# The copy of the transposed probabilities on ScalarE instead of VectorE, and the chunk loop written out

**Profile.** How to read it: one execution, slowest core, us unless ns; L and a number is a source line. 1 busy time by engine, 2 the same in 40 slices (tenths; PEclk the granted TensorE clock), 3 DMA queues, 4 the chain that set the end, 5 groups by cost and what they waited for, 6 DMA issues and landing times.

```text
span 1775.5 us, 19157 instructions
## 1 busy us (share of the span) xinstructions
PE 1304.2 (73%) x5865; PEld 718.5 (40%) x5865; DVE 1298.6 (73%) x2016; ACT 629.1 (35%) x1374; POOL 440.7 (25%) x208
## 2 busy tenths in 40 slices
PE   5999955789677965689857885578867796755354
PEld 3774422357333421347533432245633442232132
DVE  4457759955699658985589866995679976892794
ACT  1322233344443324325344223334544333332441
POOL 3000007600143003820044001760024200440340
PEclk9559977896689976996679996789769997756556
DMA  5002200000001210000001110000000110000000
GB/s 185 1 1 61 65 24 1 24 1 1 1 18 37 56 46 0 24 1 1 1 5 36 45 48 24 1 1 1 1 1 27 41 58 6 1 1 0 0 0 6
DMA packets 29067, 37.81 MB, mean 21 GB/s; under 512 B 5568, under 2 KB 27616, under 8 KB 28320
## 3 DMA queue, kind: packets, MB, share of 16 engines
q1 hardware_dynamic: 26848, 35.46, 6.7%
q10 hardware_dynamic: 2112, 1.05, 0.2%
HBM read 35.45 MB, written 1.05 MB: 21 GB/s over the span
## 4 chain that ended last, share of the span: by engine, by line
issue 35%; PE 26%; DVE 20%; POOL 10%; ACT 5%; DVEq 1%; POOLq 0%; ACTq 0%
DVE hs L1331 10%; POOL dBu L1479 6%; PE pa L606 3%; PE pa L403 3%; PE pa L473 3%; PE pm L634 2%; POOL kT L1451 2%; PE pm L641 2%; PE pm L661 1%; PE pa L501 1%; DVE yT L1272 1%; DVE rot L1164 1%; DVE rot L1173 1%; POOL qT L1451 1%; PE pm L652 1%
## 5 line engine op out<-in xcount | busy, mean ns | idle before, releaser
L1331 DVE TENSOR_TENSOR_SCAN hs<-dA,state,dBu 128x512 f32<-128x512 f32 x256 | 399.9, 1603 | 24.2 <-ACT dA L899 17.2
L1479 POOL TENSOR_TENSOR dBu<-du,b_row 128x1024 f32<-128x1024 f32 x128 | 333.6, 2606 | 249.7 <-ACT b_row L741 183.4
L690 PE MATMUL pm<-bc_p,w_sel_bc 96*128 96x512 bf16 x256 | 113.9, 462 | 264.8 <-DVE hs L1341 200.9
L899 ACT ACTIVATE dA<-dt,w_a_neg 128x512 f32<-128x512 f32 x256 | 170.1, 713 | 47.3 <-DVE hs L1331 45.7
L741 ACT ACTIVATE b_row<-pm 128x512 f32<-128x512 f32 x128 | 76.1, 595 | 303.0 <-PE pm L690 254.3
L690 PEld LDWEIGHTS pm<-bc_p,w_sel_bc 96*128 96x128 bf16 x256 | 27.9, 110 | 379.3 <-DVE hs L1341 271.2
L825 ACT ACTIVATE rot<-pa 128x512 f32<-128x512 f32 x132 | 78.8, 597 | 286.1 <-PE pa L571 277.1
L661 PE MATMUL pm<-w_ident,hs 128*128 128x128 f32 x1024 | 168.5, 320 | 0.0
L1341 DVE TENSOR_TENSOR hs<-hs,pm 128x1024 f32<-128x1024 f32 x128 | 156.3, 1221 | 5.8 <-PE pm L690 1.4
L661 PEld LDWEIGHTS pm<-w_ident,hs 128*128 128x128 f32 x1024 | 151.4, 168 | 19.9 <-issue 10.8
L1164 DVE SCALAR_TENSOR_TENSOR rot<-rot,pa 128x512 f32<-128x512 f32 x132 | 90.2, 683 | 69.7 <-ACT rot L825 69.5
(11 more groups left out here) (252 smaller groups left out, 1979.9 us busy)
## 6 DMA issues: line engine op xcount, KB each, us to landing
ring<-in_experts SPq DMA_DIRECT2D x128, 192.0 KB, 2.3
tab<-in_tab SPq DMA_DIRECT2D x4, 1024.0 KB, 4.8
xin<-in_x SPq DMA_DIRECT2D x4, 256.0 KB, 2.8
w_expert_w<-in_expert_w SPq DMA_DIRECT2D x1, 1024.0 KB, 7.0
out_y<-fin ACTq DMA_DIRECT2D x4, 256.0 KB, 3.1
w_wq<-in_wq SPq DMA_DIRECT2D x1, 512.0 KB, 3.8
w_wk<-in_wk SPq DMA_DIRECT2D x1, 512.0 KB, 4.6
w_sel_moe<-in_sel_moe SPq DMA_DIRECT2D x1, 512.0 KB, 6.2
```

The source lines that it names most:

```text
L690: pe.matmul(pm[:, bank, :], sel_bc[:, row:row + 1].to_broadcast([n, P]), bc_p[:, :], start=True, stop=True)\
L899: last = act.activation(dA[:, i % 2, j, :], dt[:, j, :], ACT.Exp, scale=A_neg[:, l, j, s:s + 1])
L1331: last = dve.tensor_tensor_scan(hs[:, i % 3, j, :], dA[:, i % 2, j, :], dBu[:, i % 2, j, :], state[:, l, j, s:s + 1], ALU.mult, ALU.add)
L1479: alone(dbu_ok, c, i + 1, pool.tensor_tensor(dBu[:, i % 2, :, :], du[:, :, :], b_row[:, i % 2, :].unsqueeze(1).to_broadcast([P, HALVES, CH ...
```

**Old kernel.**

- median of 3 runs: 1766.83 us
- profiled execution, its own time: 1777.29 us
- its span in the trace: 1775.5 us
- TensorE (PE) busy: 1304.2 us, 73%
- VectorE (DVE) busy: 1298.6 us, 73%
- ScalarE (ACT) busy: 629.1 us, 35%
- GpSimd (POOL) busy: 440.7 us, 25%
- mean granted TensorE clock: 0.798

**Reference program.**

```python
xn = layernorm(x)
x = x + attention(xn) + moe(xn)          # layer 0
xn = layernorm(x)
x = x + mamba_stack(xn) + experts(xn)    # layer 1

def attention(x):                        # 16 heads of width 8
    q, k, v = rope(x @ Wq), rope(x @ Wk), x @ Wv
    s = q @ k.T * scale + alibi          # keys at most 64 tokens back
    local = softmax(where(causal & band, s, -inf)) @ v
    kg, vg = k[::64], v[::64]            # 32 global keys, no mask
    return (local + softmax(q @ kg.T * scale) @ vg) @ Wo
...
def moe(x): ...          # 64 experts of width 64, top 6, and a shared one
def mamba_stack(x): ...  # 2 layers: conv, selective scan of 256 channels x 16 states, MLP
def experts(x): ...      # 16 experts of 128 x 128, top 6, gated
```

**Modification.** The copy of the transposed probabilities moves from VectorE to ScalarE. There it stands in the same step, ahead of the exponentials. ScalarE now takes part in two more steps at the end of each chunk's attention. The semaphores and the buffers are the same.

The loop is written out: the list of steps is walked for every chunk with plain integers. The sizes of the chunks stand in a tuple, SIZES, with four entries of 512, so that the shapes are the same; slices such as `hs[:, i % 3, :, :]` become `hs[:, i % 3, :, 0:N(c)]` with N(c) = 512 in all functions. In GpSimd's prologue one memset stands last instead of first.

```diff
 class Signal:
 
 
-    def __init__(self, sem, per):
-        self.sem, self.per = sem, per
+    def __init__(self, sem, fixed, tiled):
+        self.sem, self.fixed, self.tiled = sem, fixed, tiled
+
+    def per(self, c):
+        return self.fixed + self.tiled * T(c)
 
     def at(self, c, k):
 
-        return c * self.per + (k + 1)
+        return sum(self.per(i) for i in range(c)) + (k + 1)
 
...
         def qk_bank(c, p):
 
-            return 2 * (p % 2) if isinstance(c, int) else 2
-
-        def run_chunks(fori, engine):
+            return 2 if c else 2 * (p % 2)
+
+        def run_chunks(engine):
 
             def go(name, c, k):
                 if name in engine:
                     engine[name](c, k)
 
-            for name, k, *_ in first_chunk:
-                go(name, 0, k)
-            with fori(0, CHUNKS - 1) as c:
-                following = c + 1
-                for _, name, k, ahead in merged:
-                    go(name, following if ahead else c, k)
-            for _, name, k, _ in last_chunk:
-                go(name, CHUNKS - 1, k)
+            for name, c, k, _ in first_chunk():
+                go(name, c, k)
+            for chunk in range(CHUNKS - 1):
+                for _, name, c, k in merged(chunk):
+                    go(name, c, k)
+            for _, name, c, k in last_chunk(CHUNKS - 1):
+                go(name, c, k)
 
...
             def att(c, n):
-                if n >= S:
+                if 2 <= n <= ATT * T(c) + 1:
+                    act.wait_ge(pT_ps.sem, pT_ps.at(c, n - 1))
+                    act.wait_ge(pv.sem, pv.at(c, max(n - 3, 0)))
+                    copy(probT[:, n % 2, :], pa[:, 2, :]).then_inc(pT_ok.sem, 1)
+                if n >= ATT * T(c):
                     return
                 k, a = divmod(n, ATT)
...
             def att(c, n):
 
+                S = ATT * T(c)
                 if n >= ATT + 2 and (n - 2) % ATT == 0:
                     heads(c, (n - 2) // ATT - 1)
                 if 2 <= n <= S + 1:
...
                     dve.wait_ge(o_mix.sem, o_mix.at(c, 4 * k))
                     dve.tensor_reduce(sum_g[:, :], prob[:, n % 2, :].rearrange("p (h k) -> p h k", h=HEADS), AX.X, ALU.add)\
                         .then_inc(s_gsum.sem, 1)
-                dve.wait_ge(pT_ps.sem, pT_ps.at(c, n + 1))
-                dve.wait_ge(pv.sem, pv.at(c, max(n - 1, 0)))
-                dve.tensor_copy(probT[:, n % 2, :], pa[:, 2, :]).then_inc(pT_ok.sem, 1)
...
-                dve.tensor_tensor(hs[:, i % 3, :, :], hs[:, i % 3, :, :],
-                                  pm[:, 1, :].unsqueeze(1).to_broadcast([P, HALVES, CHUNK]), ALU.mult).then_inc(hc_ok.sem, 1)
+                dve.tensor_tensor(hs[:, i % 3, :, 0:N(c)], hs[:, i % 3, :, 0:N(c)],
+                                  pm[:, 1, 0:N(c)].unsqueeze(1).to_broadcast([P, HALVES, N(c)]), ALU.mult).then_inc(hc_ok.sem, 1)
...
-            run_chunks(pool.Fori, {
+            run_chunks({
```

More of the change, by code:

```diff
@@ L23 @@
 CHUNK = 512
-CHUNKS = SEQ // CHUNK
 TILES = CHUNK // P
+SIZES = (512, 512, 512, 512)
+CHUNKS = len(SIZES)
 HEADS, HD = 16, 8
@@ L60, with N, T, before @@
 ATT = HPG + 1
+def N(c):
+    return SIZES[c]
+def T(c):
+    return SIZES[c] // P
+def before(c):
+    return CHUNK if c == 0 else SIZES[c - 1]
+def first_tile(c):
+    return sum(SIZES[:c]) // P
 class Signal:
-    def __init__(self, sem, per):
-        self.sem, self.per = sem, per
+    def __init__(self, sem, fixed, tiled):
+        self.sem, self.fixed, self.tiled = sem, fixed, tiled
+    def per(self, c):
+        return self.fixed + self.tiled * T(c)
     def at(self, c, k):
-        return c * self.per + (k + 1)
+        return sum(self.per(i) for i in range(c)) + (k + 1)
 def build(nc, t, out):
@@ L278, in build, with tiles_of, tab_of, steps @@
         m1_ps, m1_ok, m2_ps, m2_ok = signal("m1_ps", L), signal("m1_ok", L), signal("m2_ps", L), signal("m2_ok", L)
-        v_tok_ps, rms_v, rms_sq, rms_rs = signal("v_tok_ps", L), signal("rms_v", 6 * 3), signal("rms_sq", 3), signal("rms_rs", 3)
+        v_tok_ps, rms_v, rms_sq, rms_rs = signal("v_tok_ps", L), signal("rms_v", 2 * 3, 3), signal("rms_sq", 3), signal("rms_rs", 3)
         xlT_ps, xlT_ok, ff_ps, fin_v = signal("xlT_ps"), signal("xlT_ok"), signal("ff_ps"), signal("fin_v", 2)
-        x_dram = t["x"].rearrange("(c n p) d -> p c n d", p=P, n=TILES)
-        out_dram = out.rearrange("(c n p) d -> p c n d", p=P, n=TILES)
+        def tiles_of(rows, c):
+            return rows.rearrange("(n p) d -> p n d", p=P)[:, first_tile(c):first_tile(c) + T(c), :]
+        def tab_of(c):
+            return t["tab"][:, :, first_tile(c) * P:first_tile(c) * P + N(c)]
         e_dram = t["experts"].rearrange("(n q) p w f -> p n q w f", q=PER)
[L285 to L294, removed]
-        norm = "ln_var ln_std ln_norm ln_turn ln_T"
[L297 to L306, removed]
+        def steps(c, names, k=0, scale=1.0):
+            return [(name, c, k, scale * COST[name] * N(c) / CHUNK) for name in names.split()]
+        def row(c, name, count):
+            return [(name, c, n, COST[name] * N(c) / CHUNK) for n in range(count)]
+        norm = "ln_var ln_std ln_norm ln_turn ln_T"
         rms = "rms_sum rms_squares rms_std rms_out"
@@ L309, in build, with end0, router @@
         end_m = "y_end y_copy y_turn y_gate m_out m_outT m_w1 m_gelu1 m_w2 m_gelu2 v_turn " + rms
-        states = steps(start_m, 0, FIRST) + row("scan", DS + 1) + steps(end_m, 0, MIDDLE)
-        states += steps("m_turn m_T " + start_m, 1, MIDDLE) + [(name, DS + 1 + n, w) for name, n, w in row("scan", DS + 1)]
-        states += steps(end_m, 1, LAST) + steps(rms + " final", LAYERS, LAST)
+        def end0(c):
+            return steps(c, "res_T x1") + steps(c, norm, 1)
+        def router(c):
+            return steps(c, "fr_logit fr_softmax") + row(c, "fr_gate", 4) + steps(c, "fr_turn fr_T")
@@ new lines, in ffn_steps, with start0, layer0 @@
+        def ffn_steps(c):
+            return row(c, "ffn", E1) + steps(c, "ffn_out")
+        def start0(c):
+            return steps(c, norm) + row(c, "qk", 2 * GROUPS) + row(c, "v", 2)
+        def layer0(c):
+            scores = row(c, "att", ATT * T(c) + 3)
+            tops = row(c, "rt_top", 5)
+            out = steps(c, "rt_logit")
+            for n, step in enumerate(scores):
+                out.append(step)
+                if n % 3 == 2 and tops:
+                    out.append(tops.pop(0))
+            return out + tops + steps(c, "o_turn moe o_T o_out rt_turn rt_T") + row(c, "moe", M)[1:]
@@ L314, in length, with states @@
+        def states(c):
+            out = steps(c, start_m, 0, FIRST) + row(c, "scan", DS + 1) + steps(c, end_m, 0, MIDDLE)
+            out += steps(c, "m_turn m_T " + start_m, 1, MIDDLE) + [(name, c, DS + 1 + n, w) for name, c, n, w in row(c, "scan", DS + 1)]
+            return out + steps(c, end_m, 1, LAST) + steps(c, rms + " final", LAYERS, LAST)
         def length(steps):
-            return sum(step[2] for step in steps)
-        def merge(tokens, stretch):
+            return sum(step[3] for step in steps)
@@ L319, in timed, with merge @@
+        def merge(tokens, after, others, stretch=None):
             def timed(steps, done, rate):
-                for name, k, w, *ahead in steps:
-                    yield done + rate * w / 2, name, k, ahead == [1]
+                for name, c, k, w in steps:
+                    yield done + rate * w / 2, name, c, k
                     done += rate * w
-            return sorted(list(timed(tokens, 0, 1)) + list(timed(states, length(end0), stretch)))
-        def of_next(steps):
-            return [(*step, 1) for step in steps]
@@ L337, in build, with merged @@
-        for n, step in enumerate(start0[3:]):
-            first_chunk += [step] + seen[n:n + 1]
-        first_chunk += layer0 + [("decay", 0)]
+            stretch = stretch or BALANCE * (length(tokens) - after) / length(others)
+            return sorted(list(timed(tokens, 0, 1)) + list(timed(others, after, stretch)))
+        def merged(c):
+            now, following = router(c), start0(c + 1)
+            beside = now[:2] + following[:4] + now[2:4] + following[4:6] + now[4:6] + following[6:7] + now[6:] + following[7:]
+            tokens = end0(c) + beside + ffn_steps(c) + layer0(c + 1)
+            return merge(tokens, length(end0(c)), states(c))
@@ new lines, in last_chunk, with first_chunk @@
+        def last_chunk(c):
+            return merge(end0(c) + router(c) + ffn_steps(c), length(end0(c)), states(c), 1)
+        seen = [(name, 0) for name in ("g_stat", "g_std", "g_norm", "g_turn", "g_T", "g_kv", "g_rot")]
+        def first_chunk():
+            steps = start0(0)
+            out = steps[:3]
+            for n, step in enumerate(steps[3:]):
+                out += [step] + [(name, 0, k, 0) for name, k in seen[n:n + 1]]
+            return out + layer0(0) + [("decay", 0, 0, 0)]
@@ L384, in _ @@
                 experts(0, n)
```

(80 more changed lines are left out.)

355 lines of the change are left out of this document (175 added, 180 removed).

**Predicted.** The prediction took TensorE to bound the kernel where attention runs. From 1766.8 us it took 9 for the copy and 2 for earlier state-space work, added 3 of doubt, and gave about 1760 us, between 1742 and 1775 us 8 times in 10.

**Effect.** New time over old: 0.9894, so faster.

The changed kernel takes 1754.53 us, the median of 19 runs; the kernel before takes 1773.51 us in 19 runs beside them. The ratio is 0.9894, 95% interval 0.9872 to 0.9916: 1.1% faster, some 19 us.

What follows compares the result with a forecast made beforehand.

Steps and rivals of the forecast that it cites:

- TensorE bounds attention: Attention steps: TensorE busy 69.22 of 70 us in the first chunk, 39.25 of 40 us inside the loop.
- most of the copy is hidden there: Attention: VectorE idles 2.43 and 2.50 us before the copy while TensorE works, so most of its time costs nothing.
- The waits for the copy fall where TensorE runs at its full clock: Attention: TensorE's transposes idle 17.9 us for the copy, in the few full-clock steps where copy, maximum and exponentials follow each other.
- The copy was forecast to give 9 us: Attention: moving the copy to ScalarE gains about half of the 17.9 us the transposes waited, some 9 us.
- earlier state-space work: VectorE, freed of the copy, gets its state-space work a little earlier in these stretches, worth perhaps 2 us.
- the maximum queueing behind the copy: Attention steps: with the copy on ScalarE, VectorE's maximum no longer queues behind it; part of the 9 us gain.
- The program without loops: Whole kernel: writing out the loop gives nearly nothing, 0 to 3 us off, as computing the values to wait for is hidden.
- The sum: Whole kernel: 1766.8 - 9 - 2 + 3 of doubt, about 1760 us.
- Faster by over 1%: Whole kernel: outcome given chance 0.2, against 0.67 for within 1% and 0.13 for slower by over 1%.

**Why the prediction was right in direction and wrong in its terms.**

**The main cause.** The kernel became faster because the copy of the transposed probabilities left VectorE in the three chunks whose attention runs beside state-space work, and TensorE then did the same matmuls in less time, as more of them ran at the upper level of its clock. The copy moved in those chunks alone, with the loop written out, took 1758.04 us; the same program with the copy on VectorE throughout took 1783.14 us, 25 us more. With the loop kept, the moved copy took 1757.23 us, 19 us less than the kernel before beside it (27 us by the ratio of 0.9845). In one trace of each straight program TensorE's busy time in the three attention stretches is 247.5 us with the copy on VectorE and 223.9 us with it on ScalarE, with 16.2 and 15.5 us idle. The granted clock in them went from 0.70, 0.70 and 0.65 to 0.70, 0.81 and 0.82. The one trace with the loop kept and the copy moved is of that kernel's longest execution, 1772.83 us, and shows no such rise (0.68, 0.71 and 0.71, with 0.72, 0.70 and 0.80 in the trace of the kernel before). The stretches differ from execution to execution, so the clock of the whole span in all executions counts for more: its median is 0.798 in 18 runs of the kernel before, 0.787 to 0.790 in the three straight kernels (31 runs) that have the copy on VectorE in these chunks, and 0.803 to 0.806 in the four kernels (37 runs) that have it on ScalarE there. Within one kernel too the time goes with the clock: of those 18 runs the shortest took 1763.75 us at 0.806, the longest 1787.07 us at 0.794.

**TensorE bounds attention, and most of the copy is hidden there: right.** In the first chunk TensorE never waited for the copy before the change, and with the loop written out it was busy for all of 69.6 us with the copy on either engine (69.62 us on VectorE, 69.56 us on ScalarE, both at a clock of 0.57). In the three later stretches it was busy 91 to 94% before.

**The waits for the copy fall where TensorE runs at its full clock: right.** The three longest, 3.05 us each, come behind steps whose four transposes took 0.66 us, behind the state-space layer's conv passes on VectorE. Behind each of them the four transposes took 1.11 or 1.12 us.

**The copy was forecast to give 9 us, and earlier state-space work 2 us more: mis-sized.** It gives 19 to 28 us. The forecast took half of the 17.9 us for which TensorE's transposes waited for the copy. That wait did shrink, to 6.2 us, but others grew: for the copy ahead of the product with the global values from 6.1 to 11.6 us, for the exponentials from 10.3 to 17.2 us. In sum TensorE waited 34.3 us for the two before and 35.0 us after, so the waits gave nothing. The step that failed was to count waits alone, of one group of matmuls, and to take TensorE's busy time as given. Its matmuls run at 2.4 or 1.2 GHz (granted clock 1.0 or 0.5); four transposes took 0.66 or 1.11 us, an attention step 2.50 or 4.45 us. One step more at the upper level gives 1.95 us, as much as many waits. TensorE's busy time over the whole span fell by 12.4 us from the kernel before to the changed one, and by 15.4 us in its attention stretches. That VectorE's earlier state-space work gives 2 us was not tested.

**The forecast named the maximum queueing behind the copy as the link that goes: not borne out.** TensorE's waits for the exponentials, which stand behind the maximum, grew from 10.3 to 17.2 us. With VectorE taking the maximum first and the copy after it, the straight program took 1789.59 us, 6 us more than with the copy first, and the transposes waited 23.1 us for the copy, not 15.5 us.

**The program without loops was forecast to give 0 to 3 us: wrong in sign.** With it alone the kernel took 1783.14 us, ratio 1.0044 (1.0023 to 1.0065), 8 us slower. Two things go against each other. The loop's end cost 4.5 us at each of two places, 7.6 us between two sums instead of 3.1 us; the forecast looked for costs of waits inside the loop and not at its end. Against these 9 us the attention stretches grew by 16.2 us in the traces (325.0 to 341.2 us), with TensorE busy 19.4 us more and a lower clock in the first and last of them (0.50 against 0.55, 0.65 against 0.80). With the copy on ScalarE the loss is not clear: the median was 1757.23 us with the loop and 1754.53 us without, the ratio 0.9845 with the loop (0.9792 to 0.9897) and 0.9894 without (0.9872 to 0.9916).

**The sum.** It says that the written-out loop takes 0 to 3 us off and then adds 3 us as doubt; its terms make 1758.8 us, given as 1760. Against the median before of 1766.8 us that was a forecast of 0.4% less; 1.1% less was measured. The time of 1754.5 us lies in the range of 1742 to 1775 us, in part by luck. Two errors were of opposite sign: 8 to 17 us too little for the copy, and 5 to 11 us too much for the program without loops. And the three runs before had a median 6.7 us below that of the 19 runs beside the changed kernel, 1773.5 us; from there a forecast of 0.4% less would have been 12 us off and not 5. "Faster by over 1%" had been given 0.2.

**What stays open.** Why the clock stays up longer with the copy on ScalarE is not settled. The traces do not show a gap of TensorE that would explain it: ahead of the steps in which one kernel fell to half clock and the other did not, TensorE stood idle 0.7 us in one and 0.25 us in the other over two steps of 8 us. Nor does the move take away the fall that follows the longest wait: 3.05 us for the copy before, 2.08 us for the exponentials after, and behind both the four transposes took 1.1 us. With three idle copies added on ScalarE ahead of the first chunk's attention, which shift all that follows by about 2 us, the kernel took 1755.94 us, ratio 0.9871. That did not take the gain away, so chance of alignment is unlikely as its cause, but only one shift was tried; between executions of one kernel a stretch does change, as the last one did in the trace of the shifted kernel (82.79 us, against 75.92 us in the changed kernel's). Why the straight program gets a lower clock is as open. It was not tried to put the loop's pauses back into it, nor to take its bounded slices and the moved memset of GpSimd apart from the loop.

**What to carry to other kernels.**

Where TensorE is full for long stretches, look at the granted clock of each stretch and at the time of one repeated group of matmuls, before and after; a change on another engine can act through them without removing a wait. Count all of TensorE's waits and not those of one group, since a wait that goes can come back a few matmuls later. A copy out of PSUM that TensorE needs for its next step did better here on ScalarE than on a VectorE that has conv passes of 4.05 us in the same stretch. Compare stretches in the traces of more than one execution, or the clocks and times of all runs, before a difference of a few us is laid to an edit. Take a change in two parts apart: here one gave 19 to 28 us and the other took 8 us.

**What the runs showed of the hardware that was not expected.**

- TensorE without a gap does not keep the upper clock. With the copy on VectorE in the straight program, it was busy for 77.46 of 77.46 us of the first chunk's attention, at a granted clock of 0.50, that is 1.2 GHz, and each group of four transposes of probabilities took 1.06 to 1.12 us. The Trainium skill, "TensorE: Matmul & The Clock Gate", section "Part 1: The HAM clock gate", says that the throttled state is the default and that activity releases it. The two levels agree with this case; that activity releases it does not hold for this stretch, and the measurement decides.
- The same stretch of matmuls takes one of several lengths: the first chunk's attention lasted 65.3, 69.6, 73.8 or 77.5 us in different kernels whose steps there were the same or differed only in who copies. With the same steps it took 69.6 us in one kernel and 77.5 us in another.
- A turn of a loop that all engines run cost 4.5 us where one chunk hands over to the next: ScalarE came back 4.4 us after the start of the last sum, and then loaded a table for 1.28 us, a load that the straight program makes 8 us after its own copy there.
